# A projection stage of eight units: two units per loop pass against an unrolled pipeline with four part buffers and fewer transfers

**Trace summary.** How to read it: one execution, slowest core, us unless ns; L and a number is a source line. 1 busy time by engine, 2 the same in 40 slices (tenths; PEclk the granted TensorE clock), 3 DMA queues, 4 the chain that set the end, 5 groups by cost and what they waited for, 6 DMA issues and landing times. The chain is left out here.

```text
span 2368.0 us, 47172 instructions
## 1 busy us (share of the span) xinstructions
PE 2090.8 (88%) x16800; PEld 1083.3 (46%) x16800; DVE 1666.4 (70%) x1943; ACT 1474.5 (62%) x3182; POOL 990.1 (42%) x861
## 2 busy tenths in 40 slices
PE   4799999999999764999999999867999999999996
PEld 2455555555555331333333433224555555555553
DVE  3778788888888365666666666137788888888883
ACT  4577777777767421365566566535677677677673
POOL 0576666666676020000000000006666666666660
PEclk8899999999999886799999999869999999999997
DMA  3011111111111013011011010000111111111111
GB/s 98 21 24 23 27 22 39 32 33 23 27 22 23 32 48 103 20 40 37 27 42 37 28 40 22 1 29 21 24 27 22 22 43 28 33 27 22 22 26 40
DMA packets 55879, 75.48 MB, mean 32 GB/s; under 512 B 8904, under 2 KB 28188, under 8 KB 55744
## 3 DMA queue, kind: packets, MB, share of 16 engines
q1 hardware_dynamic: 55744, 73.68, 11.9%
HBM read 30.79 MB, written 8.39 MB: 17 GB/s over the span
## 5 line engine op out<-in xcount | busy, mean ns | idle before, releaser
L1194 DVE TENSOR_REDUCE nm<-psr 128x1 f32<-128x640 f32 (+6 forms) x352 | 353.9, 1028 | 168.8 <-PE psr L837 167.2
L1524 POOL TENSOR_TENSOR t<-qkn,rope_n 128x512 f32<-128x512 f32 x256 | 395.2, 1565 | 83.0 <-DVE qkn L1010 83.0
L1511 POOL TENSOR_TENSOR pr<-pr,psum_e 128x512 f32<-128x512 f32 x256 | 261.5, 1043 | 368.0 <-DVE psum_e L988 367.7
L1365 ACT ACTIVATE pr<-ps,nmax 128x128 f32<-128x128 f32 x1024 | 278.6, 387 | 10.6 <-DVE nmax L1038 10.1
L646 PE MATMUL ps<-wqkv_s,hs 128*128 128x512 f32 x512 | 248.2, 608 | 26.4 <-DVE hs L969 9.1
L1353 ACT ACTIVATE prT<-psr 128x512 f32<-128x512 f32 x256 | 140.0, 597 | 194.4 <-PE psr L691 193.4
L1438 ACT ACTIVATE y_in<-ps 128x512 f32<-128x512 f32 x320 | 182.7, 597 | 123.3 <-PE ps L860 101.2
L1530 POOL TENSOR_TENSOR t<-t 128x512 f32<-128x512 f32 x128 | 221.6, 1731 | 86.6 <-DVE t L1020 78.5
L1438 ACT ACTIVATE t<-ps 128x512 f32<-128x512 f32 (+2 forms) x304 | 152.9, 530 | 136.0 <-PE ps L860 103.5
L1548 POOL COPY gel<-y_att 128x256 f32<-128x256 f32 x16 | 6.4, 402 | 529.6 <-PE ps L873 529.5
L1038 DVE TENSOR_REDUCE nmax<-ps 128x8 f32<-128x1024 f32 x128 | 155.9, 1218 | 71.8 <-PE ps L677 71.7
(11 more groups left out here) (152 smaller groups left out, 4247.5 us busy)
## 6 DMA issues: line engine op xcount, KB each, us to landing
vprev<-vown SPq DMA_DIRECT2D x260, 128.0 KB, 2.3
prT<-scratch SPq DMA_DIRECT2D x24, 144.0 KB
pr<-scratch SPq DMA_DIRECT2D x72, 48.0 KB
wqkv_s<-wqkv SPq DMA_DIRECT2D x4, 768.0 KB, 4.7
scratch<-qT SPq DMA_DIRECT2D x24, 128.0 KB, 2.4
scratch<-oT SPq DMA_DIRECT2D x24, 128.0 KB, 2.3
qkn<-scratch SPq DMA_DIRECT2D x20, 144.0 KB
vown<-scratch SPq DMA_DIRECT2D x60, 48.0 KB
```

The lines of the kernel that those rows point to most:

```text
L1194: dve.tensor_reduce(nm[:, g % 2, heads[0]:heads[0] + len(heads), t], where[:, :, 0:(t + 1) * P] if 2 <= t < 4 else flat, axis=AX, op=ALU.m ...
L1365: last = act.activation(pr[:, u, j, :], ps_s[:, j // 4, (j % 4) * P:(j % 4 + 1) * P], ACT.Exp, bias=nmax[:, u, j:j + 1])
L1511: pool.tensor_tensor(half, half, psum_e[:, b % 2, 1, 4 * h:4 * h + 4].unsqueeze(2).broadcast_to([P, 4, P]), ALU.mult).then_inc(p_norm.sem, 1)
L1524: pool.tensor_tensor(dst, src, tab, ALU.mult).then_inc(t2_done.sem, 1)
```

**Starting point.**

| what | before |
|---|---|
| time, median of 3 (lowest to highest) | 2370.67 us (2370.28 to 2372.46) |
| the profiled execution: its time, its span | 2370.19 us, 2368.0 us |
| busy share of the span | PE 88%, DVE 70%, ACT 62%, POOL 42% |
| projection stage 839.60 to 935 us | 858 to 935 us: PE busy 34.85 of 77.00 us, DVE 43.09, ACT 12.59, POOL 15.69 |
| mean granted TensorE clock, share of 2.4 GHz | 0.91 from 839.60 to 858 us, 0.68 from 858 to 935 us, 0.50 from 935 to 960 us |

**Task.**

```python
def _attention_mc(x, Wq, Wk, Wv, Wo):
    B, S, D = x.shape                      # 4, 1024, 128
    H, hd = (NUM_HEADS, HEAD_DIM)          # 16, 8
    q = (x @ Wq.T).reshape(B, S, H, hd).transpose(0, 2, 1, 3)
    k = (x @ Wk.T).reshape(B, S, H, hd).transpose(0, 2, 1, 3)
    v = (x @ Wv.T).reshape(B, S, H, hd).transpose(0, 2, 1, 3)
    q = _rope(q)
    k = _rope(k)
    ...
x = x + 0.5 * ffn(layernorm(x))
x = x + _attention_mc(layernorm(x), Wq, Wk, Wv, Wo)
x = x + 0.5 * ffn(layernorm(x))
```

**Patch.** The stage becomes eight units in an unrolled sequence, in which VectorE alternates the rotation of unit n with the subtracts of unit n-1, and ScalarE the second part of n-1 with the first part of n. The parts have four buffers in place of two, and the rests have a tile of their own, apart from the tile of the sine products. The value projections read the normed input directly, so VectorE's two copies a pass into a staging tile are gone. Queries and keys have a scratch tensor each; the queries' layout is (head, dim, part, token), so that one transfer stores three parts, and a unit has four stores in place of six. The keys' stack repeats each row three times in a row, the queries' stack is repeated whole three times, so that each is loaded by one transfer: a head takes two in place of four. The rows of ones take one transfer in place of four. The stacks of group 0 are issued behind unit 1, those of group 1 behind unit 3.

```diff
@@ -141,6 +138,10 @@
                                   oT[:].rearrange("p j b q -> p (j b q)"))]
         v_all = y_att[:].rearrange("p b t -> p (b t)")[:, 4:4 + TOK]
         o_all = y_mid[:].rearrange("p b t -> p (b t)")[:, 4:4 + TOK]
+        parts = [t.bitcast(BF16)[:, 0:6 * CW].rearrange("p (a j t) -> p a j t", a=2, j=3)
+                 for t in (qT[:].rearrange("p b j q -> p (b j q)"), oT[:].rearrange("p j b q -> p (j b q)"),
+                           o_all[:, 0:3 * CW], o_all[:, 3 * CW:6 * CW])]
+        resid = [t.rearrange("p (a t) -> p a t", a=2) for t in (sqk[:], o_all[:, 6 * CW:8 * CW])]
 
         y_flat, t1_flat, t2_flat = (t[:].rearrange("p a t -> p (a t)") for t in (y_in, t1, t2))
 
...
@@ -166,7 +167,8 @@
         nparts = sb("nparts", [P, GROUP, 3, NT], BF16)
         nT = sb("nT", [GROUP * 3 * NT, 2, P], BF16)
         orec = sb("orec", [P, 2, NT // 2, GROUP])
-        scratch = nc.dram_tensor("scratch", (2, HEADS, 3, GD, S), BF16, kind="Internal").ap()
+        scratch_q = nc.dram_tensor("scratch_q", (HEADS, GD, 3, S), BF16, kind="Internal").ap()
+        scratch_k = nc.dram_tensor("scratch_k", (HEADS, 3, GD, S), BF16, kind="Internal").ap()
 
 
         one = lambda name, per: Count(sem(name), per)
...
@@ -531,21 +532,21 @@
             sp.dma_start(gcos, g_cos).then_inc(gw_in, 16)
             sp.dma_start(gsin, g_sin).then_inc(gw_in, 16)
 
-            def store_parts(b):
-
-                for u in range(2):
-                    sp.wait_ge(gp1, 2 * b + u + 2)
-                    sp.wait_ge(gp2, 2 * b + u + 2)
-                    sp.wait_ge(gp3, 2 * b + u + 2)
-                    for a in range(2):
-                        for j in range(3):
-                            sp.dma_start(scratch[a, bass.ds(b * GH, GH), j, :, u * CW:(u + 1) * CW],
-                                         parts[u][:, a, j, :]).then_inc(gparts_out[u], 16)
+            def store_parts(n):
+
+                b, u = divmod(n, 2)
+                sp.wait_ge(gp1, n + 1)
+                sp.wait_ge(gp2, n + 1)
+                sp.wait_ge(gp3, n + 1)
+                heads, at = slice(b * GH, (b + 1) * GH), slice(u * CW, (u + 1) * CW)
+                sp.dma_start(scratch_q[heads, :, :, at], parts[n % 4][:, 0, :, :]).then_inc(gparts_out[n % 4], 16)
+                for j in range(3):
+                    sp.dma_start(scratch_k[heads, j, :, at], parts[n % 4][:, 1, j, :]).then_inc(gparts_out[n % 4], 16)
 
             def load_ones(d):
 
-                for c in range(GROUP):
-                    sp.dma_start(kst[d][9 * GD:9 * GD + 3, c, :], stack_ones).then_inc(tail_in[d], 16)
+                sp.dma_start(kst[d][9 * GD:9 * GD + 3, :, :],
+                             stack_ones.unsqueeze(1).broadcast_to([3, GROUP, S])).then_inc(tail_in[d], 16)
 
             def load_stacks(g):
 
...
@@ -553,11 +554,10 @@
                     sp.wait_ge(p2_ps, exp_count(g - DEEP, len(EXP_JOBS) - 1))
                 for c in range(GROUP):
                     head = g * GROUP + c
-                    src = scratch[0, head:head + 1, :, :, :].rearrange("o j d t -> (o j d) t").unsqueeze(0)
-                    sp.dma_start(qst[g % DEEP][0:9 * GD, c, :], src.broadcast_to([3, 3 * GD, S])).then_inc(st_in[g % DEEP][c], 16)
-                    for j in range(3):
-                        sp.dma_start(kst[g % DEEP][3 * GD * j:3 * GD * (j + 1), c, :],
-                                     scratch[1, head:head + 1, j, :, :].broadcast_to([3, GD, S])).then_inc(st_in[g % DEEP][c], 16)
+                    q = scratch_q[head:head + 1, :, :, :].rearrange("o d j t -> (o d j) t").unsqueeze(0)
+                    sp.dma_start(qst[g % DEEP][0:9 * GD, c, :], q.broadcast_to([3, 3 * GD, S])).then_inc(st_in[g % DEEP][c], 16)
+                    k = scratch_k[head:head + 1, :, :, :].rearrange("o j d t -> (o j d) t").unsqueeze(1)
+                    sp.dma_start(kst[g % DEEP][0:9 * GD, c, :], k.broadcast_to([3 * GD, 3, S])).then_inc(st_in[g % DEEP][c], 16)
 
             def store_max(g):
 
...
@@ -568,16 +568,15 @@
             for b in range(B):
                 need(sp, v_lo[b], DEPTH, 0, 1)
                 need(sp, v_hi[b], DEPTH, 0, 0)
-            store_parts(0)
-            for u in range(2):
-                sp.wait_ge(gparts_out[u], 96 * 2)
-            for g in range(2):
-                load_ones(g)
-                load_stacks(g)
-            with sp.Fori(1, B) as b:
-                store_parts(b)
-            for u in range(2):
-                sp.wait_ge(gparts_out[u], 96 * (B + 1))
+            for n in range(2 * B):
+                store_parts(n)
+                if n in (1, 3):
+                    for k in (n - 1, n):
+                        sp.wait_ge(gparts_out[k], 64)
+                    load_ones(n // 2)
+                    load_stacks(n // 2)
+            for k in range(4):
+                sp.wait_ge(gparts_out[k], 128)
             load_ones(2)
             load_stacks(2)
             store_max(0)
...
@@ -796,28 +795,25 @@
 
 
             pe.wait_ge(gw_in, 48)
-            with pe.Fori(0, B) as b:
-                for u in range(2):
-                    z = y_in[:, bass.ds(b, 1), 1 + u * CW:1 + (u + 1) * CW].rearrange("p a t -> p (a t)")
-                    pe.wait_ge(n_out, 1 + 2 * BLOCKS)
-                    pe.wait_ge(grot, 2 * (2 * b + u) + 1)
-                    for j in range(2):
-                        last = pe.matmul(ps_qk[:, j, :], gw_s[:, j, :], z, start=True, stop=True)
-                    last.then_inc(gqk_ps, 1)
-                    pe.wait_ge(grot, 2 * (2 * b + u) + 2)
-                    for j in range(2):
-                        last = pe.matmul(ps_s[:, j, :], gw_s[:, 2 + j, :], z, start=True, stop=True)
-                    last.then_inc(gqk_ps, 1)
-                for u in range(2):
-                    pe.wait_ge(gz_done, 2 * b + u + 1)
-                    pe.wait_ge(gv_sb, 2 * b + u + 1)
-                    for i in range(4):
-                        last = pe.matmul(psr[:, u, i * P:(i + 1) * P], zs[u][:, i * P:(i + 1) * P], gw_s[:, 4, :],
-                                         start=True, stop=True)
-                    last.then_inc(gv_ps, 1)
-
-            pe.wait_ge(gv_sb, 2 * B + 2)
-            pe.wait_ge(grot, 4 * B + 2)
+            pe.wait_ge(n_out, 1 + 2 * BLOCKS)
+            for n in range(2 * B):
+                z = y_in[:, n // 2, 1 + n % 2 * CW:1 + (n % 2 + 1) * CW]
+                upto(pe, grot, 2 * n - 1)
+                for j in range(2):
+                    last = pe.matmul(ps_qk[:, j, :], gw_s[:, j, :], z, start=True, stop=True)
+                last.then_inc(gqk_ps, 1)
+                upto(pe, grot, 2 * n)
+                for j in range(2):
+                    last = pe.matmul(ps_s[:, j, :], gw_s[:, 2 + j, :], z, start=True, stop=True)
+                last.then_inc(gqk_ps, 1)
+                upto(pe, gv_sb, n - 1)
+                for i in range(4):
+                    last = pe.matmul(psr[:, n % 2, i * P:(i + 1) * P], z[:, i * P:(i + 1) * P], gw_s[:, 4, :],
+                                     start=True, stop=True)
+                last.then_inc(gv_ps, 1)
+
+            pe.wait_ge(gv_sb, 2 * B)
+            pe.wait_ge(grot, 4 * B)
 
             def max_job(g, k):
 
...
@@ -1146,41 +1142,44 @@
             steps(dve, step, 0)
             norm(1, xf, y_in, False)
 
-            def stage_z(b, u):
-                dve.wait_ge(n_out, 1 + 2 * BLOCKS)
-                dve.tensor_copy(zs[u].unsqueeze(1), y_in[:, bass.ds(b, 1), 1 + u * CW:1 + (u + 1) * CW]).then_inc(gz_done, 1)
-
-
-
-
             dve.wait_ge(gw_in, 48)
             v3 = lambda t, u: t[:, u, :].rearrange("p (a t) -> p a t", a=2)
-            with dve.Fori(0, B) as b:
-                for u in range(2):
-                    both = lambda t: t[:, u * CW:(u + 1) * CW].unsqueeze(1).broadcast_to([P, 2, CW])
-                    dve.wait_ge(gqk_ps, 2 * (2 * b + u) + 1)
-                    dve.wait_ge(gp3, 2 * b + 1)
-                    dve.tensor_tensor(v3(t1, u), ps_qk[:], both(gcos), ALU.mult).then_inc(grot, 1)
-                    dve.wait_ge(gqk_ps, 2 * (2 * b + u) + 2)
-                    dve.tensor_tensor(v3(t2, u), ps_s[:], both(gsin), ALU.mult).then_inc(grot, 1)
-                    dve.wait_ge(gv_ps, 2 * b + u + 1)
-                    stage_z(b, u)
-                for u in range(2):
-                    dve.wait_ge(gp1, 2 * b + u + 2)
-                    dve.tensor_tensor(v3(t2, u), v3(t1, u), parts[u][:, :, 0, :], ALU.subtract).then_inc(gr1, 1)
-                for u in range(2):
-
-                    dve.wait_ge(gv_ps, 2 * b + u + 3)
-                    dve.tensor_scalar(
-                        v_all[:, bass.ds(b * S, S)].rearrange("p (h t d) -> p t h d", h=GH, t=NT)[:, 4 * u:4 * u + 4, :, :],
-                        psr[:, u, :].rearrange("p (t h d) -> p t h d", t=4, d=GD), 1.0, None, ALU.mult).then_inc(gv_sb, 1)
-                for u in range(2):
```

(91 more changed lines are left out.)

**Effect.** The edit saved 1.5% of the run time.

The changed kernel takes 2335.37 us, median of 4 runs (2332.38 to 2336.49), against 2371.57 us before (2370.28 to 2372.66): a ratio of 0.9846, 95% interval 0.9832 to 0.986, or 36 us. The forecast was 2351 us, in a range from 2342 to 2361 us; the kernel gained almost twice what was forecast.

A forecast was written before the change was run, and what follows sets the result against it. With the stall gone, VectorE was taken to bound the stage: 847.8 + 56 (seven units of 8 us) + 9 puts the memset near 913 us, 19 us sooner than 931.80 us; predicted 2351 us, range 2342 to 2361 us.

The forecast's parts named there:

- The stall and its cause: Projection stage, second pair: VectorE idle 22.13 us for buffers whose stores are issued behind two groups' stack loads; the change removes it.
- The time of a unit: Projection stage: 8 us a unit, from about 7.6 us on VectorE and possibly slower TensorE units; seven units follow the first.
- TensorE at its lower clock: Projections: about 9.5 us a unit where a pair takes 3.78 us, against 4.7 us at 1.88 us; some units possibly so.
- The hold-up: Once a unit, GpSimd's 2.46 us sum holds up one VectorE subtract from SBUF: 3.30 us instead of 1.22 us.
- The ends of the stage: First unit's rotations from 844.40 to about 847.8 us; after the last units, 9 us of last sum, copies and subtracts.
- The attention behind it keeps its pace: Attention behind the projection stage: pace unchanged, so no gain counted there.
- Its shorter load issues are off its path: Attention's stack loads, eight issues a group in place of sixteen: the shorter issuing gains the attention no time.
- The rival that would have made it slower: Stage: buffers still wait 22 us behind loads, TensorE at 3.78 us a pair sets 9.6 us a unit; 2385 us; slower 0.03.

**Why the prediction was right in its direction and wrong in its size.**

The main cause of the outcome is that VectorE no longer stands idle for part buffers whose stores SyncE issues behind the loads of stacks. (A part buffer holds a unit's bf16 parts of queries and keys until they are stored; a stack is what the attention loads of them.) The projection stage, from VectorE's first rotation (its multiplication by the tables of cosines and sines) to the memset behind the last unit, fell from 87.40 to 59.38 us, 28.0 of the 35.0 us by which the two profiled spans differ. Of these 28 us, 22 are that idle time, and 6 come with the new order of the units: the old order needs 65.3 us without its stall, and the new one 59.4 us. No run divides these 6 us between the overlap of neighbouring units, the staging copies that were dropped (0.42 us each, eight in all) and TensorE's shorter pairs of projections.

**The stall and its cause: right.** The prediction put the idle 22.13 us down to two groups' loads that are issued ahead of the second pass's stores, and expected it to vanish. With fewer transfers alone the idle time fell to 8.34 us and the kernel took 2357.78 us. In the new order with two buffers the waits for a buffer were 22.1 us with the old transfers and 7.7 us with the merged ones; with four buffers there were none, with either set of transfers. So in the new order four buffers are what ends the stall, and the fewer transfers alone would have ended only part of it. The old order with four buffers was not run.

**The time of a unit: this term of the sum failed.** The prediction took 8 us a unit: 7.6 us of VectorE's work with a subtract held up by GpSimd's sum, and a bit more for TensorE at its lower clock. Measured were 6.9 us, and 5.9 us for the first. Both parts were wrong. VectorE isn't full: it works 5.3 us a unit and waits 1.6 us for ScalarE's copy. The hold-up fell on the other side, since the subtract starts about 0.1 us ahead of the sum: the sum takes 3.34 us in place of 2.35 us, and the subtract its 1.22 us. What sets the period is the chain of rotation, sum, copy and subtract; in the first unit, where the sum met no subtract and took 2.35 us, the chain was a microsecond shorter. And TensorE's granted clock was 0.90 of 2.4 GHz over the stage where it had been 0.73, and a pair of projections took 1.99 us and never the 3.78 us of the lower level in the steady part. From the end of the first unit's rotations to that of the last one's the stage took 47.4 us (846.83 to 894.21 us) where the sum had 56 us: 8.6 us of the miss. The ends of the stage were forecast to within 0.6 us (3.4 and 9 us; measured 3.6 and 8.5 us). With 1.1 us ahead of the stage and 5.9 us behind it, which the forecast put at nothing, this makes up the miss of about 16 us.

That VectorE and GpSimd shut each other out here was tested by moving one VectorE operation, so that GpSimd started first: its sum fell to 2.35 us, the subtract rose to 2.99 us, and the period stayed at 6.91 us. This is what the Trainium skill says in "SBUF — State Buffer", section "Who interferes with whom": a VectorE instruction with two SBUF inputs contends with a GpSimd instruction that reads SBUF, and issue order decides which of them blocks. The traces agree.

**"The attention behind it keeps its pace": wrong by 6 us.** From the memset to the end the changed kernel takes 1430.3 us where it took 1436.2 us. The output projection took 33.42 us at a granted clock of 0.59 where it had taken 35.05 us at 0.50, and the normalization after it 29.63 us at 0.81 where it had taken 31.72 us at 0.77; in the loop of groups one group in place of two took 36.7 us where the others take 35.1 us. No run isolates what moves the clock there. In the kernels with other mixtures of the change's parts everything behind the memset took 1432 to 1441 us in single profiles; 10 us of the longest were lost in the stretch with the late store of maxima. The 6 us as a whole are therefore not shown to belong to the change. Part of them may: the output projection and the normalization together took 61.2 to 64.4 us in all five kernels with the new order, and 66.8 and 66.9 us in the two with the old one. Why is open. The code ahead of the stage gave 1.1 us more; in all kernels the first rotation started between 843.0 and 845.1 us.

**"Its shorter load issues are off its path": right for the kernel as it stands, with no room to spare.** With the old transfers put back the stage stayed at 59.41 us, but TensorE waited 8.6 us in place of 1.3 us for the first group's maxima, whose store stood behind the last loads in SyncE's queue; the kernel took 2346.61 us in place of 2335.37 us. Having shortened the stage, the change needs the shorter queue.

**The rival that would have made it slower** wanted 22 us of waits and a low clock to stay. The waits did stay where the new order kept two buffers and the old transfers, but a unit without a wait took 6.9 us and not 9.6 us, so even that kernel, at 2362.44 us, was faster than before.

**What to carry to other kernels.**

Where one queue issues stores that free a buffer and loads that nobody waits for yet, count the issues ahead of the store and compare them with the time until the buffer is wanted: more buffers buy that time, fewer and larger transfers shorten it, and after either look at what else stands late in the same queue. In a pipeline of several engines add up the loop from one unit to the next through all engines, not only the work of the busiest one. Where two engines shut each other out, ask which one starts first, since the wait goes to the other; here both orders gave 6.9 us a unit, one by the loop and one by a full VectorE.

**What the runs showed of the hardware that was not expected.**

The time that SyncE takes to issue a transfer hardly depends on its size here between 48 and 384 KB. A store of 384 KB took 0.54 to 0.61 us where the queue was free, one of 128 KB 0.64 us (three in 1.92 us); a load of 144 KB from DRAM took 0.71 to 0.85 us, one of 48 KB 0.73 us (three in 2.19 us). Smaller transfers went both ways: in the changed kernel the rows of ones, 24 KB, took 0.25 to 0.29 us, and four of 6 KB with the first group's maxima 3.04 us. Behind the loads of two groups (sixteen of 144 KB) the same stores took longer to issue in the kernel with fewer transfers alone, 1.45 us and three in 3.70 us; behind the loads of one group, in the changed kernel, they took 0.56 us and three in 1.92 us. No run shows what slows them.

An instruction of VectorE or GpSimd that is shut out by the other at SBUF is drawn as a longer instruction and not as idle time: GpSimd's sum at 3.34 us in place of 2.35 us, VectorE's subtract at 2.99 us in place of 1.22 us. So GpSimd was busy for 26.01 us of the stage in place of 19.89 us with the same eight sums.
